# A Walsh-Hadamard stage moved from the hidden activations to the second FFN weight matrix

## The diff under test

The butterflies of distance 32 are taken on W2's blocks rather than on the hidden's: with a, b the hidden blocks i and i + 32 and A, B the W2 blocks, (a + b)A + (a - b)B = a(A + B) + b(A - B). The host orders W2 so that a chunk holds blocks i, i+1, i+32, i+33; a chunk is loaded in two halves, VectorE makes their sum (into a spare buffer that goes round) and difference (in place), and TensorE reads those. The late butterflies are spread: 21 of half 0 after the last products, the others between the weight butterflies. Evictions of the output are now in VectorE's order after a given chunk.

```diff
--- before.py
+++ after.py
@@ -67,7 +67,7 @@
             at += 1
         steps.append(now)
     assert at == len(body), at
-    return steps, late, [(i, 32) for i in range(32)]
+    return steps, late
 
 
 def butterfly_places(pairs):
@@ -86,6 +86,32 @@
 
     return ([(hb, qb) for hb in range(SPLIT) for qb in range(2)] +
             [(hb, qb) for qb in range(2) for hb in range(SPLIT, NHB)])
+
+
+def seam_schedule():
+
+
+    first = [[(0, 7 * n + k) for k in range(7)] for n in range(3)]
+    rest = [(0, k) for k in range(21, 32)] + [(1, k) for k in range(32)]
+    per_chunk = [0, 0, 2, 3] + [2, 3] * 16
+    chunks = []
+    for k in per_chunk:
+        chunks.append(rest[:k])
+        rest = rest[k:]
+    assert not rest
+    return first, chunks
+
+
+def ring_places(at, spare):
+
+    ring = [[a, a + 2 * KB] for a in at]
+    out = []
+    for c in range(64):
+        a, b = ring[c % len(at)]
+        out.append((a, b, spare, a))
+        ring[c % len(at)] = [a, spare]
+        spare = b
+    return out
 
 
 def down_sequence():
@@ -119,21 +145,20 @@
 
     x_own = x_h.rearrange("(t w p) n -> p t w n", w=2, p=128)
 
-    steps, late, top = butterfly_order()
+    steps, late = butterfly_order()
     body_pairs = [p[:2] for now in steps for p in now]
-    moves, place = butterfly_places(body_pairs + late + top)
+    moves, place = butterfly_places(body_pairs + late)
     n_body = len(body_pairs)
-    n_late = len(late)
     ffn_seq = ffn_sequence()
     n_ffn = len(ffn_seq)
     down_seq = down_sequence()
-    block_order = [b for i in range(32) for b in (i, i + 32)]
-
-    def top_done(half, i):
-
-        if half == 0:
-            return 2 * (n_body + n_late + 2 * i + 1)
-        return 2 * (n_body + 2 * n_late + 32 + i + 1)
+    seam_first, seam_chunks = seam_schedule()
+    seam_order = [p for now in seam_first + seam_chunks for p in now]
+
+    def blocks_done(half, part):
+
+        index = 16 + 2 * (part % 8) + 1
+        return 2 * (n_body + seam_order.index((half, index)) + 1)
 
     es = contextlib.ExitStack()
     with es:
@@ -208,9 +233,9 @@
 
         ring_at = [202, 4, 8, 12, 16, 36, 40, 44, 48, 52, 56, 20, 24, 28, 32]
         ring_free = [0, 124, 124, 124, 124, 125, 125, 126, 126, 127, 127, 128, 128, 128, 128]
-        ring = [view(at * KB, BF16, 4 * 512) for at in ring_at]
+        w2_at = [[view(at, BF16, 2 * 512) for at in ats] for ats in ring_places([at * KB for at in ring_at], 68 * KB)]
         out_sb = [view((60 + 2 * i) * KB, F32, 512) for i in range(4)]
-        n_ring = len(ring)
+        n_ring = len(ring_at)
 
         def sem(name):
             return es.enter_context(nc.semaphore(name))
@@ -241,7 +266,7 @@
         v_v, v_mask, v_max, v_rl, v_scale = sem("v_v"), sem("v_mask"), sem("v_max"), sem("v_rl"), sem("v_scale")
         v_attn = sem("v_attn")
         v_x1, v_bn, v_mv, v_rs2, v_ap2 = sem("v_x1"), sem("v_bn"), sem("v_mv"), sem("v_rs2"), sem("v_ap2")
-        v_hid, v_bf, v_out = sem("v_hid"), sem("v_bf"), sem("v_out")
+        v_hid, v_bf, v_w2, v_out = sem("v_hid"), sem("v_bf"), sem("v_w2"), sem("v_out")
 
         g_xb = sem("g_xb")
 
@@ -353,7 +378,9 @@
                     e.wait_ge(p_down, 8 * ((c - n_ring) // 16) + 8)
                 else:
                     e.wait_ge(p_w2free, c - n_ring + 1 - (c - n_ring) // 16)
-                e.dma_start(out=ring[r][:, :], in_=w2_h[c * 128:(c + 1) * 128, :]).then_inc(d_w2[r], 16)
+                for i in range(2):
+                    e.dma_start(out=w2_at[c][i][:, :],
+                                in_=w2_h[c * 128:(c + 1) * 128, i * 1024:(i + 1) * 1024]).then_inc(d_w2[r], 16)
 
         @block.tensor
         def _(e):
@@ -545,25 +572,29 @@
                     hb1, qb1 = ffn_seq[n - 1]
                     e.wait_ge(v_hid, n)
                     hadamard(k, hb1, qb1, qb1 + 1)
-            e.wait_ge(v_hid, n_ffn)
-            hadamard(2 * NHB - SPLIT - 1, NHB - 1, 1, 2)
-
-            for half, c in down_seq:
+            for n, (half, c) in enumerate(down_seq):
                 db, part = c // 16, c % 16
                 g = 2 * db + half
+                if n == 2:
+                    e.wait_ge(v_hid, n_ffn)
+                    hadamard(2 * NHB - SPLIT - 1, NHB - 1, 1, 2)
                 if half == 0:
-                    e.wait_ge(d_w2[c % n_ring], 16 * (c // n_ring + 1))
+                    e.wait_ge(v_w2, 2 * (c + 1))
                 if db == 0:
-                    e.wait_ge(v_bf, top_done(half, 2 * part + 1))
+                    e.wait_ge(v_bf, blocks_done(half, part))
                 if half == 1 and c == 0:
                     e.wait_ge(a_h, 2 * NHB - SPLIT)
+                i0 = 2 * part
+                blocks = (i0, i0 + 1, i0 + 32, i0 + 33)
                 for q in range(4):
                     if db > 0 and part == 0:
                         e.wait_ge(v_out, 4 * (g - 2) + q + 1)
+                    if n == 0 and q % 2 == 0:
+                        e.wait_ge(v_hid, n_ffn - 1 + q // 2)
                     for i in range(4):
                         ins = e.matmul(pf(4 * half + q),
-                                       hid[place[block_order[4 * part + i]]][:, half * 512 + q * 128:half * 512 + (q + 1) * 128],
-                                       ring[c % n_ring][:, i * 512:(i + 1) * 512],
+                                       hid[place[blocks[i]]][:, half * 512 + q * 128:half * 512 + (q + 1) * 128],
+                                       w2_at[c][2 + i // 2][:, (i % 2) * 512:(i % 2 + 1) * 512],
                                        start=(part == 0 and i == 0), stop=(part == 15 and i == 3))
                     if part == 15:
                         ins.then_inc(p_down, 1)
@@ -801,35 +832,48 @@
                     done += 1
             product(2 * SPLIT + 2)
             product(2 * SPLIT + 3)
-            late_0 = 0
+
+            def late_butterfly(half, k):
+                butterfly(n_body + k, done, half * 512, (half + 1) * 512)
+
             for n in range(2 * SPLIT + 4, n_ffn):
                 product(n)
-                e.wait_ge(a_h, NHB)
-                for _ in range(8):
-                    butterfly(n_body + late_0, done, 0, 512)
-                    late_0 += 1
-                    done += 1
-            for k in range(late_0, n_late):
-                butterfly(n_body + k, done, 0, 512)
-                done += 1
-            e.wait_ge(a_h, 2 * NHB - SPLIT)
-            for k in range(32):
-                butterfly(n_body + n_late + k, done, 0, 512)
-                done += 1
-                if k < n_late:
-                    butterfly(n_body + k, done, 512, TQ)
-                    done += 1
-            for k in range(32):
-                butterfly(n_body + n_late + k, done, 512, TQ)
-                done += 1
-
-            for g in range(8):
-                half = g % 2
+                if n < n_ffn - 1:
+                    e.wait_ge(a_h, NHB)
+                    for half, k in seam_first[n - 2 * SPLIT - 4]:
+                        late_butterfly(half, k)
+                        done += 1
+
+            def w2_butterfly(c):
+
+                a, b, total, diff = w2_at[c]
+                e.wait_ge(d_w2[c % n_ring], 32 * (c // n_ring + 1))
+                if c > 0:
+                    e.wait_ge(v_w2, 2 * c)
+                else:
+                    e.wait_ge(v_hid, n_ffn)
+                e.tensor_tensor(out=total[:, :], in0=a[:, :], in1=b[:, :], op=ALU.add).then_inc(v_w2, 1)
+                e.tensor_tensor(out=diff[:, :], in0=a[:, :], in1=b[:, :], op=ALU.subtract).then_inc(v_w2, 1)
+
+            def evict_out(g):
                 for q in range(4):
                     e.wait_ge(p_down, 4 * g + q + 1)
                     e.wait_ge(d_x1in[q], 16 * (g + 1))
-                    e.tensor_tensor(out=out_sb[q][:, :], in0=out_sb[q][:, :], in1=pf(4 * half + q),
+                    e.tensor_tensor(out=out_sb[q][:, :], in0=out_sb[q][:, :], in1=pf(4 * (g % 2) + q),
                                     op=ALU.add).then_inc(v_out, 1)
+
+            for c in range(64):
+                for half, k in seam_chunks[c] if c < len(seam_chunks) else []:
+                    if half == 1 and k == 0:
+                        e.wait_ge(a_h, 2 * NHB - SPLIT)
+                    late_butterfly(half, k)
+                    done += 1
+                w2_butterfly(c)
+
+                for g in range(8):
+                    if c == min(63, 16 * (g // 2) + 15 + (LAG if g % 2 else 0) + 1):
+                        evict_out(g)
+
 
     return nc
 
@@ -864,7 +908,7 @@
     w1 = np.asarray(L0_ffn_W1, dtype=np.float32).reshape(NHB, 128, NDC, 128).transpose(0, 3, 2, 1)
     w3 = np.asarray(L0_ffn_W3, dtype=np.float32).reshape(NHB, 128, NDC, 128).transpose(0, 3, 2, 1)
     w13 = np.ascontiguousarray(np.stack([w1, w3], axis=2).reshape(NHB * 128, 2 * D))
-    order = [b for i in range(32) for b in (i, i + 32)]
+    order = [b for i in range(0, 32, 2) for b in (i, i + 1, i + 32, i + 33)]
```

## The program it belongs to

```python
def ffn(x, W1, W2, W3):                     # x 2048 wide, hidden 8192 wide
    hidden = silu(x @ W1.T) * (x @ W3.T)
    hidden = fwht(hidden)                   # Walsh-Hadamard over 8192: butterflies a + b, a - b
    return hidden @ W2.T                    #   at distances 1, 2, ..., 4096, then / sqrt(8192)

x = x + attention(layernorm(x))
x = x + ffn(layernorm(x))
```

## The kernel as it stood

| what | value |
|---|---|
| time, median of 3 runs | 2377.28 us (2374.05 to 2676.91) |
| profiled execution: its own time | 2372.46 us |
| its span on the slowest core | 2370.9 us |
| TensorE (PE) busy | 2202.8 us, 93% |
| VectorE (DVE) busy | 870.1 us, 37% |
| ScalarE (ACT) busy | 441.3 us, 19% |
| GpSimd (POOL) busy | 127.1 us, 5% |
| L564, matmuls of the second FFN matmul | x2048, busy 446.6 us, idle before 16.5 us |
| L790 / L792, butterfly additions / subtractions | x256 each, busy 142.7 / 141.3 us |
| L667, silu of one 128x512 block | x128, mean 597 ns |
| loads of w2, 512 KB each | x64, 6.7 us from issue to landing |

### One profiled run, no edit

One profiled execution on the slowest core, in us unless ns is written; L12 is line 12 of the kernel. 1 busy time (PEld: TensorE's weight loads), 2 busy tenths in 40 slices (PEclk: granted clock), 3 DMA queues, 4 the chain that ended last, 5 costly groups with the idle time before them and its releaser, 6 DMA issues.

```text
span 2370.9 us, 29341 instructions; the slowest of 8 cores (2363.6 to 2370.9 us)
## 1 busy us (share of the span) xinstructions
PE 2202.8 (93%) x11456; PEld 1104.7 (47%) x11456; DVE 870.1 (37%) x1562; ACT 441.3 (19%) x640; POOL 127.1 (5%) x196
## 2 busy tenths in 40 slices
PE   2999999999996369999999999999999988999999
PEld 2646556556644124444444444444444433444444
DVE  4635555555554434412223213521412385000000
ACT  3633332332331210311111111111111100000000
POOL 0000000000000150000000000000000100000000
PEclk9999999999998579999999999999999999999999
DMA  8355545554547436544444444444444545575661
GB/s 216 125 87 104 90 85 97 89 94 86 93 76 175 106 69 107 181 80 77 71 72 71 74 79 79 71 72 71 74 78 80 83 87 89 76 146 90 134 114 54
DMA packets 189944, 225.48 MB, mean 95 GB/s; under 512 B 156272, under 2 KB 156400, under 8 KB 174832
## 3 DMA queue, kind: packets, MB, share of 16 engines
q0 software_dynamic: 24576, 142.62, 34.8%
q1 hardware_dynamic: 165232, 80.98, 14.5%
HBM read 303.26 MB, written 16.78 MB: 135 GB/s over the span
## 4 chain that ended last, share of the span: by engine, by line
PE 83%; DVE 7%; DMA 5%; ACT 2%; issue 2%; DVEq 0%; SPq 0%; ACTq 0%; POOLq 0%
PE pfd L531 18%; PE pfd L533 18%; PE pfd L564 17%; PE pfd L390 7%; PE pfd L377 7%; PE pfd L502 5%; PE pfd L380 4%; DMA arena<-arena 4%; PE pfd L464 3%; PE pfd L448 3%; DVE arena L790 2%; DVE arena L734 2%; ACT arena L634 1%; DVE arena L792 1%; DMA arena<-x 1%
## 5 line engine op out<-in xcount | busy, mean ns | idle before, releaser
L531 PE MATMUL pfd<-arena 128*128 128x512 bf16 x2048 | 777.4, 380 | 5.3 <-ACT arena L644 4.9
L533 PE MATMUL pfd<-arena 128*128 128x512 bf16 x2048 | 777.4, 380 | 0.0
L564 PE MATMUL pfd<-arena 128*128 128x512 bf16 x2048 | 446.6, 381 | 16.5 <-DVE arena L792 16.4
L783 DVE TENSOR_TENSOR arena<-arena,pfd 128x512 bf16<-128x512 bf16 x128 | 88.0, 688 | 640.4 <-ACT arena L667 640.4
L564 PEld LDWEIGHTS pfd<-arena 128*128 128x128 bf16 x2048 | 201.1, 98 | 261.8 <-issue 23.2
L531 PEld LDWEIGHTS pfd<-arena 128*128 128x128 bf16 x2048 | 200.6, 98 | 247.8 <-issue 7.0
L533 PEld LDWEIGHTS pfd<-arena 128*128 128x128 bf16 x2048 | 200.6, 98 | 242.2 <-issue 1.4
L390 PE MATMUL pfd<-arena 128*128 128x256 bf16 x2048 | 236.4, 274 | 5.4 <-ACT arena L606 4.6
L377 PE MATMUL pfd<-arena 128*128 128x512 bf16 x1024 | 231.3, 381 | 2.7 <-DMA arena<-wk 2.7
L634 ACT ACTIVATE arena<-pfd,arena 128x256 bf16<-128x256 f32 (+7 forms) x128 | 156.3, 1221 | 391.1 <-DVE arena L734 343.6
L667 ACT ACTIVATE arena<-pfd 128x512 bf16<-128x512 f32 x128 | 76.5, 597 | 773.8 <-PE pfd L533 773.8
(11 more groups left out here) (55 smaller groups left out, 954.2 us busy)
## 6 DMA issues: line engine op xcount, KB each, us to landing
arena<-w POOLq DMA_DIRECT2D x64, 1024.0 KB, 8.1
arena<-w POOLq DMA_DIRECT2D x64, 512.0 KB, 6.7
arena<-x SPq DMA_DIRECT2D x16, 1024.0 KB, 6.8
arena<-wv POOLq DMA_DIRECT2D x8, 1024.0 KB, 9.3
arena<-wk POOLq DMA_DIRECT2D x8, 1024.0 KB, 9.8
arena<-wq POOLq DMA_DIRECT2D x8, 1024.0 KB, 8.8
arena<-wo POOLq DMA_DIRECT2D x4, 2048.0 KB, 14.7
arena<-x POOLq DMA_DIRECT2D x4, 2048.0 KB, 20.2
```

The costliest lines, as they stand in the source:

```text
L531: e.matmul(pf(2 * (n % 2)), w[:, dc * 128:(dc + 1) * 128], rhs, start=(dc == 0), stop=(dc == NDC - 1))
L533: ins = e.matmul(pf(2 * (n % 2) + 1), w[:, D + dc * 128:D + (dc + 1) * 128], rhs, start=(dc == 0), stop=(dc == NDC - 1))
L564: ins = e.matmul(pf(4 * half + q), hid[place[block_order[4 * part + i]]][:, half * 512 + q * 128:half * 512 + (q + 1) * 128], ring[c % n_r ...
```

## On the chip

Change in run time: -0.78%.

The kernel with the change takes 2358.4 us (median), the kernel before 2376.04 us in the runs beside it: 0.9922 of the time before, 95% interval 0.9909 to 0.9936, so about 18 us faster. The profiled execution took 2357.29 us, with a span of 2355.7 us on its slowest core, core 6.

The account below looks back on a forecast made before the run. TensorE bounds the kernel, locally the hand-over to the second FFN matmul: waits of 16.4 and 2.2 us plus lower-clock 2.2 and 2.0 make 22.8; about 2.7 stay, 20 saved, so 2358 us, range 2350 to 2372.

Parts of the forecast that it names:

- 20 us of saving: Whole kernel: the hand-over to the second FFN matmul costs 22.8 us, about 2.7 us of idle stay, 20 us saved.
- The hole that the forecast left ahead of the first down matmul: Before the first down matmul VectorE still does silu 0.6, product 0.7 and weight pair 1.4, leaving about 2.7 us idle.
- VectorE and TensorE even: After the first down matmul, a chunk costs VectorE 3.1 to 3.9 us, mean 3.5, against TensorE's 3.45 us.
- no lasting stall: Second FFN matmul: VectorE gains some 4 us of lead in two chunks; from the thirteenth TensorE needs 6.9 us each.
- each stretch at a lower clock: Matmuls after each long wait run at a lower granted clock, costing 2.2 us for the first 23 and 2.0 for 280.
- the two holes: At the hand-over TensorE stood still 16.4 us in two waits for the last subtractions of VectorE's butterflies.
- The strongest way to a slower kernel: Late loads expose a 1.39 us pair on each of 49 refilled chunks: 68 us, 2425 us; over 2% slower has 0.05.

## Review

### Why the prediction was right

**The main cause.** In the kernel before, VectorE's queue of 104 half-width butterflies behind the last product, 0.865 us each or 90 us, set when TensorE could start half 0, half 1 and the second group of columns: it waited 8.84 us for the first and 7.52 us for the second, and came to the third just as the queue ended. With the change only the last product and one pair on the weights stand ahead of the first down matmul (a matmul of the second FFN product): TensorE waits 3.08 us there and, but for 0.1 us on one core, nowhere behind it, in place of 18.6 us before, and some 4 us that matmuls took longer at a lower granted clock went with the waits. The whole change takes 20.2 us out of the stretch from the start of the last product matmul to that of the last down matmul (465.9 to 445.7 us), and the move of the butterflies and the new order of the queue each do part of that. With the move to the weights but half 0's late butterflies and the last Hadamard matmul in the old order, the stretch was 455.2 us; with the new order alone, the butterflies left on the hidden, 451.1 us. The forecast did not part the two, and "the work went to the weights" is only half of the story: the order alone gives 14.8 us, the move with part of the order 10.7, and the last 5.4 us need both. No run has the move without any of the order.

**The size, by its terms.** The forecast was 20 us of saving and 2358 us; measured were 20.2 us in the stretch and 2358.4 us. That the time fits to half a microsecond is luck: the forecast took 20 us off 2377.28, and the medians measured side by side, 2376.04 and 2358.4 us, are 17.6 us apart. The hole that the forecast left ahead of the first down matmul, 2.7 us for a silu, a product and a pair on the weights, was 3.08: silu and product came as forecast, and the start of the first pair and of the first matmul behind their releasers added the rest.

The forecast had VectorE and TensorE even, at 3.5 us a chunk each, and expected no lasting stall. There was none: on the slowest core TensorE ran 2016 matmuls without a gap behind the second chunk. But VectorE's 3.5 us was too much. These are the starts of its additions for the third, fourth and fifth chunk, with three late butterflies between the first two and two between the others:

```profile
1912.49 0.68 DVE L855 TENSOR_TENSOR arena<-arena 128x1024 bf16<-128x1024 bf16 x1
...
1916.10 0.68 DVE L855 TENSOR_TENSOR arena<-arena 128x1024 bf16<-128x1024 bf16 x1
...
1918.84 0.68 DVE L855 TENSOR_TENSOR arena<-arena 128x1024 bf16<-128x1024 bf16 x1
```

They lie 3.61 and 2.74 us apart, mean 3.17, where the forecast had 3.9 and 3.1. So VectorE gained some 0.3 us a chunk on TensorE instead of keeping level.

**The step that was right for the wrong reason.** The forecast counted each stretch at a lower clock (2.2 and 2.0 us) as a term of its own, beside the two holes. As an account of the time that TensorE lost the sum is right. As a list of things that can be won one by one it is wrong: with the holes of the kernel before filled by matmuls that nobody reads, but for some 2 us of the second, the stretch was still 465.8 us. The 208 matmuls behind the first hole took 45.1 us where they took 47.09 before, and on one core those behind the second kept the higher clock too (112 in 24.33 us, 26.02 on the other seven). TensorE only came earlier to the next wait, for the first unit of half 1 and then for the first eviction, which stood at the end of the same queue. That third meeting point, 92 us after the last product, is missing in the forecast; in the profile before it showed as no wait at all, or one of 0.4 us, according to the core. The total came out right all the same: with the change TensorE, on the slowest core, waits at none of the later points, the evictions among them.

**The other side.** The strongest way to a slower kernel was that the refilled chunks (those whose buffer an earlier chunk had) come late, each load being two now and VectorE having to work on it before TensorE. It did not come about, but it was nearer than the 13.8 us between a slot's release and its need suggest. VectorE waits for these loads in the stretch (total, times, longest), and on the slowest core none of it reaches TensorE:

```profile
DVE arena L855 <- DMA arena<-w: 242.9, 47, 10.2
```

The tightest refilled chunk on that core is the nineteenth; VectorE's rows for it:

```profile
1988.97 0.69 DVE L855 TENSOR_TENSOR arena<-arena 128x1024 bf16<-128x1024 bf16 x1 [6.21 <-DMA arena<-w]
1989.58 0.69 DVE L856 TENSOR_TENSOR arena<-arena 128x1024 bf16<-128x1024 bf16 x1
```

Its pair ends at 1990.27 us. TensorE needs it 24 units of 3.454 us and one Hadamard matmul (0.2 us) after the first down matmul's start at 1909.64, at 1992.7 us (a unit is the 16 matmuls of one chunk on one half; 2351.7 - 1909.64 - 0.2 = 441.9 us for 2047 matmuls): 2.5 us were left, less the 0.35 us from a pair's end to the first matmul. Some other cores had less. On core 4 the thirty-fifth chunk used all of it up, behind a wait of 11.45 us for its load:

```profile
2099.55 0.68 DVE L856 TENSOR_TENSOR arena<-arena 128x1024 bf16<-128x1024 bf16 x1
```

The pair ends at 2100.23 us, and the chunk's first matmul starts at 2100.38, 0.31 us after the matmul before it in place of 0.216. So 0.1 us was lost there, and loads slower still would have opened a hole.

**The queue of the loads.** There are 128 issues on GpSimd in place of 64, at 539 ns each against 532 before, beside a VectorE that works all through the stretch. The Trainium skill, SBUF — State Buffer, "Who interferes with whom", says that a VectorE operation with two SBUF inputs contends with a GpSimd instruction that reads SBUF, not with one that only writes it; the trace agrees in so far as the issues are 7 ns longer, no more. That an issue reads no SBUF is not shown.

### What to carry to other kernels

Where two engines hand over, add up the slower engine's queue from the hand-over to each point at which the other one needs it (first chunk, second half, first eviction), and compare the points: a hole, or the slow clock behind it, can be won only if the next point comes earlier too. A linear step that can be put on either operand may be worth moving to the one that is needed later, piece by piece, but try the order of the queue first: here that alone gave 14.8 of 20.2 us. And look for waits of 0.4 us or none, where two engines meet by chance: one of them was the next bound here.

### What the runs showed of the hardware that was not expected

A hole of 3.08 us ahead of the first down matmul is the same on all eight cores after the change, but on core 0 alone it lowered the clock. Its timeline and windows:

```profile
1906.26 9.90 PE L595 MATMUL pfd<-arena 128*128 128x512 bf16 x32 [3.08 <-DVE arena L856]
```

```profile
1906.00:1910.00 4.00, 3.74 (x9) 1.34 (x10) 3.53 (x8) 0.00 (x0) 1.75 (x4) 0.50 0.95 162
1910.00:1914.00 4.00, 4.00 (x15) 1.64 (x14) 3.79 (x10) 0.00 (x0) 0.00 (x0) 0.75 1.05 214
1914.00:1920.00 6.00, 6.00 (x30) 2.74 (x28) 5.69 (x14) 0.60 (x1) 0.00 (x0) 1.00 1.05 175
```

32 matmuls took 9.90 us there and 7.07 us on the other seven cores, so the same hole cost 2.8 us more on that core: 0.50 is the lower of TensorE's two levels, 1.2 GHz. In the kernel before with extra matmuls in its holes, shorter holes did it too: 2.3 to 2.4 us of idle on seven cores, where the 112 matmuls behind took 26.02 us (granted clock 0.79 on core 3 over 8 us), against 24.33 us on core 5 behind 1.20 us. And 2.2 us of idle ahead of the last Hadamard matmul lowered the clock on core 5 alone, where the 40 extra matmuls behind it took 10.23 us (granted clock 0.84 over 10 us) and 8.79 us on the others. So a hole of 2 to 3 us may or may not cost clock, and the metric is that of the slowest core. The Trainium skill, TensorE: Matmul & The Clock Gate, "What's actually happening", names the same two levels and says that the number of matmuls that run at the lower one at a kernel's start varies from run to run. Behind this hole the trace shows the like from core to core: none on seven cores, and on core 0 some 13 of the first 32 (2.8 us more, at 3.74 us for 9 matmuls in the first window).
